# Two attention layers: first heads' rows stored apart, and their stacks loaded in the projection block

### What does this kernel compute?

```python
# full attention (L0_attn_b), all 2048 tokens
qkv = x @ W_qkv + b_qkv                     # 128 -> 3 * 128
energy = einsum('bqhe,bkhe->bqhk', q, k)
attn = softmax(energy, axis=-1) / sqrt(128)
out = einsum('bihv,bvhd->bihd', attn, v).reshape(B, N, 128) @ W_out + b_out

# banded attention (L1_attn_b): keys at most 128 tokens away
scores = einsum('bhqd,bhkd->bhqk', q, k) / sqrt(8)
scores = where(abs(i - j) <= 128, scores, -1e30)
out = x + einsum('btd,ed->bte', softmax(scores) @ v, w_out) + b_out
```

### What was edited?

A class `Stacks` now owns the two rings of stacks and their semaphores, and lives across both blocks. In the projection block the sync queue first sets the ones of all ring buffers. Once the q rows are ready it stores the first heads' rows of q (the first 8 rows in the full layer, 16 in the banded one) and then the other heads' rows, waits for the first alone, and loads the first heads' q stacks. It then does the same for k, with the other heads' rows of k stored from ScalarE's queue. The block ends after ScalarE has waited for all of the other heads' rows. In `attend`, the wait for the ones stands behind the first head's maxima instead of ahead of them.

```diff
+class Stacks:
+    def __init__(self, nc, m, ctx, name, head):
+        self.ring, self.ahead = head.RING, head.RING // 3
...
+    def load_q(self, sp, t):
+        for i in range(3):
+            sp.dma_start(self.qs[t.s][i * 3 * HD:(i + 1) * 3 * HD, :],
+                         self.parts[0, bass.ds(t.j, 1), i].to_broadcast([3, HD, T])).then_inc(self.stacked[t.s], 16)
+    def load_k(self, sp, t):
+        sp.dma_start(self.ks[t.s][0:ROWS, :], self.parts[1, bass.ds(t.j, 1)].rearrange("o i d t -> (o i d) t").unsqueeze(0)
+                     .to_broadcast([3, 3 * HD, T])).then_inc(self.stacked[t.s], 16)
...
-def project_heads(nc, m, name, w):
+def project_heads(nc, m, name, w, stacks):
...
+    EARLY = stacks.ahead * HD
...
             second_part(2 * NB - 1)
+            act.wait_ge(third_ready, 2 * NB)
+            for j in range(3):
+                act.dma_start(m.parts_dram[1, stacks.ahead:, j], parts[EARLY:, 1, j, :]).then_inc(rest_stored, 16)
+            act.wait_ge(rest_stored, 6 * 16)
...
         def _(sp):
+            for r in range(stacks.ring):
+                sp.dma_start(stacks.ks[r][ROWS:AUG, :].rearrange("a (i p) -> a i p", p=P), m.ones_bf[0:3 * NT, :]
+                             ).then_inc(stacks.ones_set, 16)
             for X in range(2):
                 sp.wait_ge(third_ready, NB * (X + 1))
                 for j in range(3):
-                    sp.dma_start(m.parts_dram[X, :, j], parts[:, X, j, :]).then_inc(parts_stored, 16)
-            sp.wait_ge(parts_stored, 6 * 16)
+                    sp.dma_start(m.parts_dram[X, 0:stacks.ahead, j], parts[0:EARLY, X, j, :]).then_inc(first_stored[X], 16)
+                for j in range(3 if X == 0 else 0):
+                    sp.dma_start(m.parts_dram[X, stacks.ahead:, j], parts[EARLY:, X, j, :]).then_inc(rest_stored, 16)
+                sp.wait_ge(first_stored[X], 3 * 16)
+                for h in range(stacks.ahead):
+                    (stacks.load_q if X == 0 else stacks.load_k)(sp, Step(0, h, stacks.ring))
...
-            for a in range(AHEAD):
-                stack(Step(0, a, RING))
-            for r in range(RING):
-                sp.dma_start(ks[r][ROWS:AUG, :].rearrange("a (i p) -> a i p", p=P), m.ones_bf[0:3 * NT, :]
-                             ).then_inc(ones_set, 16)
             steps(sp, step)
...
-            pe.wait_ge(ones_set, RING * 16)
             for u in range(U):
                 take_max(Step(0, 0, RING), u)
+            pe.wait_ge(ones_set, RING * 16)
             turn_neg(Step(0, 0, RING))
```

More of the change, by code:

```diff
@@ L881, in _ @@
                 sp.wait_ge(stored, 16 * CHUNKS)
-def project_heads(nc, m, name, w):
+class Stacks:
+    def __init__(self, nc, m, ctx, name, head):
+        self.ring, self.ahead = head.RING, head.RING // 3
+        self.qs = [ctx.enter_context(nc.sbuf_tensor(f"{name}_qs{r}", [AUG, T], BF16)) for r in range(self.ring)]
+        self.ks = [ctx.enter_context(nc.sbuf_tensor(f"{name}_ks{r}", [AUG, T], BF16)) for r in range(self.ring)]
+        self.stacked = [m.sem(f"{name}_stacked{r}") for r in range(self.ring)]
+        self.ones_set = m.sem(f"{name}_ones_set")
+        self.parts = m.parts_dram
+    def load_q(self, sp, t):
[6 more added lines that the diff above has]
+def project_heads(nc, m, name, w, stacks):
     proj_ready = m.sem(f"{name}_proj_ready")
@@ L894, in project_heads @@
     v_copied = m.sem(f"{name}_v_copied")
-    parts_stored = m.sem(f"{name}_parts_stored")
+    first_stored = [m.sem(f"{name}_first_heads_stored{X}") for X in range(2)]
+    rest_stored = m.sem(f"{name}_other_heads_stored")
     x_added = m.sem(f"{name}_x_added")
     NB = T // BANK
+    EARLY = stacks.ahead * HD
     with ExitStack() as ctx, nc.Block() as block:
@@ L1082, in out_tiles, with attend @@
         return attn.rearrange("p (c g) d -> p c g d", g=4)
-def attend(nc, m, name, w, head):
+def attend(nc, m, name, w, head, stacks):
     RING = head.RING
-    stacked = [m.sem(f"{name}_stacked{r}") for r in range(RING)]
-    ones_set = m.sem(f"{name}_ones_set")
+    qs, ks, stacked, ones_set = stacks.qs, stacks.ks, stacks.stacked, stacks.ones_set
     v_set = m.sem(f"{name}_v_set")
@@ L1136, in sb @@
             return ctx.enter_context(nc.sbuf_tensor(f"{name}_{n}", shape, dt))
-        qs = [sb(f"qs{r}", [AUG, T], BF16) for r in range(RING)]
-        ks = [sb(f"ks{r}", [AUG, T], BF16) for r in range(RING)]
         vh = sb("vh", [P, RING, NT, VC])
@@ L1168, in stack @@
                     sp.wait_ge(scores_ready, (t.j - (RING - 1)) * V)
[L1169 to L1174, removed]
+                stacks.load_q(sp, t)
+                stacks.load_k(sp, t)
             def put_neg(t):
@@ L1179, in put_neg @@
                              ).then_inc(neg_rows, 16)
-            AHEAD = RING // 3
+            AHEAD = stacks.ahead
             def step(t):
@@ L2101, in attention_narrow @@
 def attention_narrow(nc, m, name, w, head, after, router):
-    project_heads(nc, m, f"{name}_in", w)
-    attend(nc, m, name, w, head)
+    with ExitStack() as ctx:
+        stacks = Stacks(nc, m, ctx, name, head)
+        project_heads(nc, m, f"{name}_in", w, stacks)
+        attend(nc, m, name, w, head, stacks)
     project_out(nc, m, f"{name}_out", w, after, router)
```

### Where does the old version spend its time?

The page is one execution under the profiler, slowest core; times in us unless marked ns, Lnnn a source line. Parts: engine busy times, 40 slices in busy tenths (PEclk is TensorE's granted clock), DMA queues, the critical chain, the costliest instruction groups (busy, mean ns, idle before and its releaser), DMA issues. The chain is left out here.

```text
span 2161.9 us, 43072 instructions
## 1 busy us (share of the span) xinstructions
PE 1869.8 (86%) x12279; PEld 1032.0 (48%) x12280; DVE 1322.5 (61%) x3145; ACT 1130.7 (52%) x2578; POOL 557.3 (26%) x545
## 2 busy tenths in 40 slices
PE   3896599999999999999779769999788629998885
PEld 3795123333233233332369655555567515665674
DVE  7455688888788788886355574443331338884411
ACT  2344137777677677777634523333335525666354
POOL 2563000000000000000056425667237420000375
PEclk6898579999899999999979889999899868999998
DMA  4673200000000000000047400000325321110145
GB/s 89 201 226 113 81 12 12 12 16 20 13 13 12 13 13 13 12 12 1 20 155 227 133 1 1 1 1 1 80 68 156 100 87 52 58 47 21 57 149 139
DMA packets 107475, 131.85 MB, mean 61 GB/s; under 512 B 26251, under 2 KB 65803, under 8 KB 107275
## 3 DMA queue, kind: packets, MB, share of 16 engines
q1 hardware_dynamic: 95179, 107.88, 16.3%
q0 software_dynamic: 9984, 20.47, 3.4%
q10 hardware_dynamic: 2112, 1.05, 0.2%
HBM read 107.09 MB, written 21.76 MB: 60 GB/s over the span
## 5 line engine op out<-in xcount | busy, mean ns | idle before, releaser
L1345 DVE TENSOR_REDUCE full_part_max<-ps 128x1 f32<-128x512 f32 x1024 | 635.6, 683 | 105.1 <-PE ps L1234 103.9
L1324 ACT ACTIVATE full_p<-ps 128x512 f32<-128x512 f32 x1024 | 539.0, 602 | 272.2 <-PE ps L1244 269.5
L1234 PE MATMUL ps<-full_ks,full_qs 72*128 72x512 bf16 x1024 | 405.2, 403 | 26.7 <-DMA full_ks<-ones_bf 26.7
L1244 PE MATMUL ps<-full_qs,full_ks 75*128 75x512 bf16 x1024 | 387.1, 388 | 9.2 <-issue 4.8
L1257 PE MATMUL ps<-full_p,full_vh 128*32 128x512 f32 x2048 | 277.6, 614 | 0.8 <-ACT full_p L1324 0.7
L1244 PEld LDWEIGHTS ps<-full_qs,full_ks 75*128 75x128 bf16 x1024 | 98.3, 99 | 316.6 <-ACT full_p L1324 235.0
L1234 PEld LDWEIGHTS ps<-full_ks,full_qs 72*128 72x128 bf16 x1024 | 101.5, 99 | 189.9 <-DVE full_part_max L1345 92.1
L1205 POOL COPY full_vh<-xn 128x128 f32 (+1 forms) x16 | 4.6, 292 | 682.5 <-PE ps L1257 682.4
L1324 ACT ACTIVATE window_p<-ps 128x384 f32<-128x384 f32 (+1 forms) x256 | 113.2, 482 | 91.7 <-PE ps L1225 89.8
L1742 POOL TENSOR_TENSOR wide_total<-wide_total,wide_p 128x512 f32<-128x512 f32 x112 | 143.1, 1277 | 69.5 <-ACT wide_p L1843 59.6
L1843 ACT ACTIVATE wide_p<-ps 128x512 f32<-128x512 f32 x128 | 76.5, 599 | 156.3 <-PE ps L1765 153.4
(11 more groups left out here) (520 smaller groups left out, 3053.1 us busy)
## 6 DMA issues: line engine op xcount, KB each, us to landing
moe0a_experts_w<-in_L_ffn_W SPq DMA_DIRECT2D x78, 256.0 KB
moe0b_experts_w<-in_L_ffn_W SPq DMA_DIRECT2D x78, 256.0 KB
moe1a_experts_w<-in_L_ffn_WuT SPq DMA_DIRECT2D x39, 256.0 KB
moe1b_experts_w<-in_L_ffn_WuT SPq DMA_DIRECT2D x39, 256.0 KB
full_qs<-parts_scratch SPq DMA_DIRECT2D x48, 96.0 KB
full_ks<-parts_scratch SPq DMA_DIRECT2D x16, 288.0 KB
window_qs<-parts_scratch SPq DMA_DIRECT2D x48, 96.0 KB
window_ks<-parts_scratch SPq DMA_DIRECT2D x16, 288.0 KB
```

What stands on the lines that cost most here:

```text
L1234: nc.tensor.matmul(bank, qs[t.s][0:ROWS, qt * P:(qt + 1) * P], ks[t.s][0:ROWS, keys], start=True, stop=True).then_inc(max_ready, 1)
L1244: last = nc.tensor.matmul(bank, ks[t.s][:, kt * P:(kt + 1) * P], qs[t.s][:, queries], start=True, stop=not head.MASKED)
L1324: nc.scalar.activation(p[:, ring, p_cols], exp_bank(t, v)[:, 0:queries.stop - queries.start], ACT.Exp, scale=w.scale).then_inc(exp_ready, 1)
L1345: nc.vector.tensor_reduce(part_max[:, u:u + 1], bank, AX.X, ALU.max).then_inc(max_taken, 1)
```

### How long did it take before?

| | |
|---|---|
| median of 3 runs | 2159.36 us (2155.57 to 2175.7) |
| profiled execution, own time | 2163.67 us |
| its span | 2161.9 us |
| mean granted TensorE clock | 0.921 |
| PE busy | 1869.8 us (86%) |
| DVE busy | 1322.5 us (61%) |
| ACT busy | 1130.7 us (52%) |
| POOL busy | 557.3 us (26%) |

### What was expected?

Transfers were taken to bound the kernel where the change acts, with stack loads the slow link. 7 us from the full layer and 12 us from the banded one made 19 us, giving 2140 us, range 2131 to 2152.

### Did it help?

The kernel needs nearly the same time, 0.45% less.

The changed kernel takes 2152.02 us (median of 20 runs, 2145.47 to 2162.57) against 2160.71 us before (20 runs). The ratio is 0.9955, with a 95% interval of 0.9939 to 0.9972: 0.28% to 0.61% faster, 6 to 13 us. The forecast was 2140 us, 19 us less than before.

The account below looks back on a forecast made before the run.

Parts of the forecast that it names:

- What bounds the starts: Both attention layers, projection end to first score matmul: TensorE waits 26.7 and 34.3 us for stores, stack loads and ones.
- the landing of the first k rows: After the k stores are issued: about 3 us in the full layer; in the banded layer near 1761.5, behind the q loads.
- the q loads: Banded layer, sync queue: six q stack loads take 7.2 us of data and end near 1760.
- the full start: Full layer: first score matmul near 240 instead of 247.06, 7 us sooner.
- The k load itself: Before the first score matmul: one k stack load, 3.6 us of data and about 3.4 us of latency.
- what follows moves up whole: After the first score matmuls: paced by the compute engines, should move up whole, 19 us in all.
- The rival: Heads: TensorE's clock recovers one head later, costing 32 us, giving 2173 us; chance 0.04 for slower by over 1%.
- the banded start: Banded layer: first k stack near 1768.5 instead of 1780.62, 12 us sooner.

### Why was the prediction right in direction and wrong in size?

The forecast was 19 us faster (2140 us, range 2131 to 2152); measured were 2152.02 against 2160.71 us, a ratio of 0.9955 (0.9939 to 0.9972).

**Main cause.** The gain comes from the ones leaving their place in the queue behind the stack loads, and the early storing and loading adds little because the first k rows land late. With the ones alone moved (set early, and waited for behind the first head's maxima), and stores and loads left as they were, the kernel took 2147.17 us (0.9945 of before), no slower than the whole change. The time from the first q store to the first score matmul (the start) fell from 26.5 to 24.4 us in the full layer and from 35.6 to 24.4 us in the banded one. With the whole change it is 23.7 and 33.3 us. In the banded layer the stores split by head and the early q loads so put back 8.9 of the 11.2 us that the ones bring there. At the first exp matmul, which takes the scores again less their maxima, 5.3 us of these 8.9 are left, as with the ones alone the negated maxima come late.

**What bounds the starts was read rightly.** The prediction said that TensorE stands still for the chain of stores, stack loads and ones, that a stack load runs on about three engines at 80 GB/s, and that in the banded layer the ones lay behind the stacks of two heads. The run with the ones alone shows the last point to be worth 11.2 us there, and the direction of the forecast came true through this part of it. One reading was a little off: VectorE, which the prediction had standing still with TensorE, still splits k for the first 5 to 7 us of that stop.

**The step that failed is the landing of the first k rows.** The prediction gave it about 3 us in the full layer, and in the banded one let the rows land 1.5 us behind the q loads. In the trace the wait after the last of these stores is 6.7 us in the full layer and 12.5 us in the banded one. Counted from the first q store, the prediction had the k rows landed at about 12.3 us (full) and 16.5 us (banded); they landed at 17.0 and 27.0 us. These 4.7 and 10.5 us are nearly all of the missing gain: 7 us were forecast for the full start and 12 us for the banded one, 2.9 and 2.3 us came, 4.1 and 9.7 us less. The landing is even later than before the change, when all rows were stored and the first k load was issued 16.3 and 16.5 us after the first q store.

**Why they land late.** The prediction knew that the loads use three engines, but did not ask how many the small stores use, met the q loads only as a queue, and put the other heads' rows, which are stored at the same time, at nothing. In the banded layer a store of two heads' rows runs on two engines (share 0.12 to 0.13 at its end), which by the sums and shares also carry the q loads and their part of all other rows. The prediction had the q loads end 15 us after the first q store; by the share three engines, as many as a load uses, work until some 22 us after it, and then two for another 4 us. Only when these are through does the k load go out. The k rows are also issued 5.7 us after they are ready, behind six q loads.

The runs agree in the main with a sum of rows on those engines at 0.154 us each. Moving the first k rows to the other queue still left 5.2 and 10.7 us from their last issue to the landing, so the order in one queue was not the cause by itself. Issuing the q loads behind the k stores took 5.7 and 8.0 us off the landing (3.7 and 7.4 us by the sum), but the k load behind it then took 11.4 and 11.9 us to the first matmul. Holding the other heads' k rows back took 3.5 and 3.7 us off the landing (3.7 us by the sum), but the later end of the block then cost as much and the kernel fell back to 2159.75 us, 0.9995 of before. Storing the first rows by head brought the banded landing 3.7 us nearer (5.5 us by the sum), while the full layer, which this does not touch, moved by 1.0 us: here the agreement is weakest. Loading the first stacks one copy at a time, so that they use more engines, brought the starts to 19.2 and 27.5 us and the kernel to 2142.85 us, 0.9907 of before.

**The k load itself** was forecast at 7.0 us from its issue to the first matmul; it took 6.7 and 6.4 us.

**That what follows moves up whole** held in the main. From the first score matmul to the first exp matmul the full layer took 44.6 us before and after, and the banded layer 11.7 us before and 12.2 us after.

**The rival did not come about.** It was that TensorE's clock, low at the start of the heads, comes back one head later. In the first 44 us of the full layer's heads the granted clock is 0.50 of full speed, the 1.2 GHz level, in both kernels, with TensorE busy for 42 of them. In the next 49 us it is 0.90 before and 0.91 after; it comes back to 1.00, the 2.4 GHz level, about 54 us after the first score matmul in either.

**Open.** The starts together came 5.1 us sooner, and the interval of the measured gain begins at 6. In each of the six variants the change of the two starts lies within the interval of the gain, so only here something is left over. The spans of the two traces differ by 10.6 us: 1.5 us of it lie before the first q store, 5.1 us are the starts, and 4.8 us lie between the full layer's first score matmul and the banded layer's first q store; behind the banded start the changed kernel loses 0.8 us. Part of the 4.8 us lies in the middle of the full layer's heads, where the granted clock dips in both kernels, and for longer in the kernel before (0.91 over 100 us against 0.97). Rows of the kernel before, then of the changed one, columns: stretch and its length, busy time of TensorE, its weight loads, VectorE, ScalarE and GpSimd, granted clock, DMA share, GB/s:

```profile
500.00:600.00 100.00, 97.57 (x501) 28.87 (x502) 79.54 (x139) 66.51 (x126) 0.59 (x2) 0.91 0.04 14
```

```profile
496.00:596.00 100.00, 97.16 (x523) 28.88 (x522) 82.79 (x144) 68.08 (x131) 0.59 (x2) 0.97 0.04 14
```

Whether such dips are shorter because of the change was not tried. The stretch between the two starts took 1498.0 us before and 1493.2 us with the change. In the six variants, which do not edit it, it took 1492.4 to 1495.7 us in four and 1485.2 and 1490.6 us in the two run on another chip. The last two alone are 5.4 us apart, so the 4.8 us need no cause in the change.

### What carries over to other kernels?

Before splitting a transfer so that a part lands early, count for each part on how many DMA engines it runs, and add up what else those engines carry. Here that number followed the outer dimension: shares of 0.12 for two heads, 0.19 for three copies, 0.74 for 24 rows and 1.01 for all sixteen heads. With small stores on two busy engines the banded k load went out 27.0 us after the first store, with large ones on sixteen after 16.5 us. When a wait is ended by the last of several transfers in a queue, first try to move the cheap one that is last, alone; here that gave as much as the whole change. When something is held back to make room, look at what waits for its end: here the block's end took back the 3.5 and 3.7 us that the landing had gained, and more.

### What was not expected of the hardware?

The second queue is no second set of engines. With the first k rows in ScalarE's queue, and the q loads in the sync queue, the rows still landed 5.2 us (full layer) and 10.7 us (banded layer) after the last issue. The Trainium skill, page "DMA: Bandwidth & Descriptors", section "Rules for kernel authors", states that queues of different issuing engines share the same 16 DMA engines and interleave there; this run agrees.

A transfer of the same bytes from the same scratch tensor to the same stacks was twice as quick with another outer dimension: from the issue of the k load to the first matmul it took 3.5 us in the full layer with three loads of 24 rows, and 6.7 us with one load whose outer dimension is three copies.
